# Tokens held with each slot's channels twice and queries made in 32-channel array tiles, in a wavelet attention kernel

**Profile.** One profiled execution on the slowest core, in us unless ns is written; L12 is line 12 of the kernel. 1 busy time (PEld: TensorE's weight loads), 2 busy tenths in 40 slices (PEclk: granted clock), 3 DMA queues, 4 the chain that ended last, 5 costly groups with the idle time before them and its releaser, 6 DMA issues.

```text
span 284.7 us, 14304 instructions; the slowest of 8 cores (279.4 to 284.7 us)
## 1 busy us (share of the span) xinstructions
PE 253.9 (89%) x6072; PEld 212.3 (75%) x6072; DVE 223.4 (78%) x428; ACT 187.9 (66%) x358; POOL 138.6 (49%) x226
## 2 busy tenths in 40 slices
PE   0897779999999999999899999999989999998983
PEld 0786668777687877877787777888778878877872
DVE  2799999999798979765687778567857989994674
ACT  2844687788967687656657777866568777856121
POOL 5273546565634664456246427465646656525000
PEclk9999999999999999999999999999999999999998
DMA  6970000730101010110011222212221422232214
GB/s 146 216 137 2 5 2 5 141 51 15 17 12 24 14 22 12 20 21 15 12 24 37 44 42 39 51 39 50 41 51 33 83 36 30 41 66 34 43 25 148
DMA packets 36970, 13.13 MB, mean 46 GB/s; under 512 B 32075, under 2 KB 34635, under 8 KB 36908
## 3 DMA queue, kind: packets, MB, share of 16 engines
q1 hardware_dynamic: 36908, 12.22, 22.5%
HBM read 6.71 MB, written 4.19 MB: 38 GB/s over the span
## 4 chain that ended last, share of the span: by engine, by line
PE 73%; DVE 9%; issue 5%; SPq 4%; DMA 4%; ACT 3%; POOL 1%; ACTq 0%; DVEq 0%; POOLq 0%
PE ps_out L1323 18%; PE ps_pair L1230 17%; PE ps_score L1259 14%; PE ps_pair L1305 11%; PE ps_score L1276 10%; PE ps_pair L1214 3%; DMA x_rows<-in_x 3%; SPq L517 2%; DVE mixed_fine L699 1%; DVE row_sums L877 1%; ACT prob L1062 1%; DVE high L691 1%; DVE prob L772 1%; DMA x_rows<-fine_out 1%; SPq L444 1%
## 5 line engine op out<-in xcount | busy, mean ns | idle before, releaser
L1323 PE MATMUL ps_out<-w_out,u_t 128*128 128x132 f32 x384 | 63.4, 289 | 1.5 <-ACT u_t L962 0.8
L962 ACT ACTIVATE prob_t<-ps_score 128x1024 f32<-128x1024 f32 (+1 forms) x48 | 44.0, 916 | 28.4 <-PE ps_score L1276 28.3
L770 DVE TENSOR_REDUCE row_max<-ps_score 128x8 f32<-128x512 f32 x72 | 49.3, 685 | 16.5 <-PE ps_score L1259 16.2
L1230 PE MATMUL ps_pair<-z_t,w_score 128*128 128x128 f32 x384 | 56.4, 290 | 1.9 <-issue 1.2
L1259 PEld LDWEIGHTS ps_score<-z_t,q_t 32*64 32x64 f32 x3072 | 39.3, 130 | 21.1 <-issue 20.3
L1323 PEld LDWEIGHTS ps_out<-w_out,u_t 128*128 128x128 f32 x384 | 50.3, 190 | 5.6 <-issue 1.4
L1230 PEld LDWEIGHTS ps_pair<-z_t,w_score 128*128 128x128 f32 x384 | 47.4, 194 | 6.1 <-issue 2.8
L772 DVE TENSOR_TENSOR prob<-ps_score,row_max 128x512 f32<-128x512 f32 x72 | 49.8, 692 | 2.5
L1259 PE MATMUL ps_score<-z_t,q_t 32*64 32x64 f32 (+1 forms) x3072 | 45.8, 229 | 5.0 <-issue 2.1
L1062 ACT ACTIVATE prob<-prob 128x1024 f32<-128x1024 f32 (+1 forms) x48 | 45.0, 937 | 0.9 <-DVE prob L772 0.8
L962 ACT ACTIVATE u_t<-ps_pair 128x512 f32<-128x512 f32 x48 | 28.6, 597 | 21.9 <-PE ps_pair L1305 21.7
(11 more groups left out here) (106 smaller groups left out, 282.8 us busy)
## 6 DMA issues: line engine op xcount, KB each, us to landing
x_rows<-in_x SPq DMA_DIRECT2D x8, 256.0 KB, 7.0
fine<-out_ring SPq DMA_DIRECT2D x48, 32.0 KB, 2.0
x_in<-fine SPq DMA_DIRECT2D x24, 64.0 KB, 3.0
out<-row_diffs SPq DMA_DIRECT2D x4, 256.0 KB, 3.0
fine_out<-out_ring SPq DMA_DIRECT2D x48, 16.0 KB, 1.7
x_rows<-fine_out SPq DMA_DIRECT2D x12, 64.0 KB, 2.7
coarse_rows<-low SPq DMA_DIRECT2D x4, 128.0 KB
x_rows<-high SPq DMA_DIRECT2D x2, 256.0 KB, 5.1
```

Source lines behind the costliest of these rows:

```text
L770: nc.vector.tensor_reduce(most[:, slots], src[:, slots], AX.X, ALU.max).then_inc(s_max, 1)
L962: copy = lambda out, src, scale=1.0: nc.scalar.activation(out, src, ACT.Copy, scale=scale)
L1230: last = mm(out, w_score[:, g.weights, head], tokens, start=True, stop=True)
L1323: last = mm(ps_out[:, head // 2, HEAD_OUT * (head % 2):HEAD_OUT * (head % 2 + 1)], u_t[:, u % 2, PART * head:PART * (head + 1)], w_out[:, ...
```

**Starting point.**

| What | Value |
|---|---|
| Time, median of 3 | 288.81 us (287.72 to 288.82) |
| Span of the profiled execution, slowest core (cores: 279.4 to 284.7) | 284.7 us |
| Busy: PE / PEld | 253.9 us (89%) / 212.3 us |
| Busy: VectorE (DVE) | 223.4 us (78%) |
| Busy: ScalarE (ACT) | 187.9 us (66%) |
| Busy: GpSimd (POOL) | 138.6 us (49%) |
| Chain that ended last | PE 73%, DVE 9%, issue 5%, DMA 4%, ACT 3% |
| Outputs, L1323 | 384 instructions, 63.4 us |
| Queries, L1230 | 384 instructions, 56.4 us |
| Scores, L1259 | 3072 instructions, 45.8 us |
| Attended values, L1305 | 1280 instructions, 37.5 us |
| Transposed probabilities, L1276 | 672 instructions, 31.4 us |

**Task.**

```python
def _axial_mhsa(x, p):
    g, b, wq, bq, wk, bk, wv, bv, wp, bp = p
    scale = KD ** (-0.5)
    for axis in (1, 2):
        X = _layernorm(x, g, b)
        Q = (X @ wq + bq).reshape(B, H, W, HEADS, KD)      # K and V alike; HEADS = 4, KD = 32
        if axis == 1:
            A = softmax(einsum('bqwnd,bkwnd->bwnqk', Q, K) * scale)
            Y = einsum('bwnqk,bkwnd->bqwnd', A, V)
        else:
            A = softmax(einsum('bhqnd,bhknd->bhnqk', Q, K) * scale)
            Y = einsum('bhnqk,bhknd->bhqnd', A, V)
        x = Y.reshape(B, H, W, HEADS * KD) @ wp + bp
    return x

# x: (4, 128, 128, 32) float32
cur, hps = x, []
for _ in range(2):
    w = _dwt2(cur)                       # Haar transform: 4 bands of 32 channels at half the size
    hps.append(w[..., C:]); cur = w[..., :C]
cur = cur + STRENGTH * _axial_mhsa(cur, lp_p)
for l in (1, 0):
    mixed = einsum('gd,bhwdc->bhwgc', mix_ws[l], hps[l] by band)
    att = _axial_mhsa(mixed as 3 * B images, hp_p)
    cur = _idwt2(concatenate([cur, hps[l] + gain * att]))
# then, over the 128 rows: moving average of 25 as trend; rfft of the rest, 64 modes
# times w_real + 1j * w_imag per mode and channel, irfft; trend + filtered
```

**Modification.** Each line's 32 channels are written twice into `z`, side by side, so four transposes instead of two make `z_t`: half r holds the slots 2r and 2r + 1, each on two groups of 32 partitions. The queries use 32 x 64 weights instead of block-diagonal 128 x 128 ones: eight matmuls with 32 channels and 128 columns, on four array tiles, which write both banks of `ps_pair`. The scores then take slot and head pair by partition group, with as many matmuls as before, but twice as many of half the width in coarse row units. The evictions of tokens are 512 wide for 256. On TensorE both halves of a unit's outputs now stand ahead of the tokens' transposes and of the transposed probabilities; before, the second half stood behind the transposed probabilities. The token transposes also wait for the queries' eviction. The setup clears no large `w_score` and copies its parts in fewer pieces.

```diff
--- before.py
+++ after.py
@@ -232,7 +232,7 @@
         w_t = sb("w_t", [PART, 2, 3, 4, CH])
         w_k_diag = sb("w_k_diag", [PART, 2, HEADS, CH])
         wp_diag = sb("wp_diag", [PART, 2, HEADS, CH])
-        w_score = sb("w_score", [PART, 2, HEADS, PART])
+        w_score = sb("w_score", [PART, 2, 2, HALF])
 
 
         w_out = sb("w_out", [PART, 2, HEADS, HEAD_OUT])
@@ -255,9 +255,9 @@
         ln_eps = sb("ln_eps", [PART, 1])
         ones_column = sb("ones_column", [PART, 1])
         x_rstd = sb("x_rstd", [PART, 2, 8])
-        z = sb("z", [PART, 2, PAIR])
+        z = sb("z", [PART, 2, 2 * PAIR])
         values = sb("values", [PART, VALUES, 8, CH])
-        z_t = sb("z_t", [PART, 2, 2 * PART])
+        z_t = sb("z_t", [PART, 2, 4 * PART])
         q_t = sb("q_t", [PART, 2, HEADS * PART])
         prob = sb("prob", [PART, 2, 2 * BLOCK])
         prob_t = sb("prob_t", [PART, 2, 2 * BLOCK])
@@ -582,7 +582,6 @@
 
             nc.gpsimd.memset(w_k_diag[:, :, :, :], 0.0)
             nc.gpsimd.memset(wp_diag[:, :, :, :], 0.0).then_inc(s_diag, 1)
-            nc.gpsimd.memset(w_score[:, :, :, :], 0.0)
             nc.gpsimd.memset(w_out[:, :, :, :], 0.0)
             nc.gpsimd.memset(ln_eps[:, :], LN_EPS)
             nc.gpsimd.memset(ones_column[:, :], 1.0).then_inc(s_zeroed, 1)
@@ -612,7 +611,7 @@
                 pool.wait_ge(s_z, p + 1)
                 if p >= VALUES:
                     pool.wait_ge(s_u, last_unit(p - VALUES) + 1)
-                nc.gpsimd.tensor_tensor(values[:, p % VALUES], lines(z[:, p % 2]), ones_column[:, :].unsqueeze(2).to_broadcast([PART, 8, CH]),
+                nc.gpsimd.tensor_tensor(values[:, p % VALUES], z[:, p % 2].rearrange("p (l d c) -> p l d c", d=2, c=CH)[:, :, 0], ones_column[:, :].unsqueeze(2).to_broadcast([PART, 8, CH]),
                                         ALU.add).then_inc(s_values, 1)
 
             def center_and_square(p):
@@ -637,13 +636,17 @@
                 if p >= 2:
                     pool.wait_ge(s_zt, p - 1)
                     pool.wait_ge(s_values, p - 1)
-                tokens = x_centered[:, :].rearrange("p (s cp c) -> p s cp c", cp=2, c=CH)
-                share = x_rstd[:, p % 2].rearrange("p (s cp) -> p s cp", cp=2)
-                to = z[:, p % 2].rearrange("p (cp s c) -> p s cp c", cp=2, c=CH)
                 if place_of(p)[0].rows:
-                    tokens = source_of(p).rearrange("p (s cp c) -> p s cp c", cp=2, c=CH)
-                    to = z[:, p % 2].rearrange("p (s cp c) -> p s cp c", cp=2, c=CH)
-                nc.gpsimd.tensor_tensor(to, tokens, share.unsqueeze(3).to_broadcast([PART, CHUNK, 2, CH]), ALU.mult).then_inc(s_z, 1)
+                    tokens, share = lines(source_of(p)), x_rstd[:, p % 2]
+                    to = z[:, p % 2].rearrange("p (l d c) -> p l d c", d=2, c=CH)
+                    nc.gpsimd.tensor_tensor(to, tokens.unsqueeze(2).to_broadcast([PART, 8, 2, CH]), share.unsqueeze(2).unsqueeze(3).to_broadcast([PART, 8, 2, CH]),
+                                            ALU.mult).then_inc(s_z, 1)
+                    return
+                tokens = x_centered[:, :].rearrange("p (s cp c) -> p s cp c", cp=2, c=CH).unsqueeze(3)
+                share = x_rstd[:, p % 2].rearrange("p (s cp) -> p s cp", cp=2).unsqueeze(3).unsqueeze(4)
+                to = z[:, p % 2].rearrange("p (cp s d c) -> p s cp d c", cp=2, d=2, c=CH)
+                both = [PART, CHUNK, 2, 2, CH]
+                nc.gpsimd.tensor_tensor(to, tokens.to_broadcast(both), share.to_broadcast(both), ALU.mult).then_inc(s_z, 1)
 
             def sum_of_heads(u):
 
@@ -995,13 +998,16 @@
 
             by_head = lambda a: a.rearrange("p (h c) -> p h c", c=CH)
 
+            def score_weights(st, product):
+
+                copy(w_score[:, st].rearrange("p hp (h2 c) -> p hp h2 c", c=CH),
+                     product.rearrange("p (h2 hp c) -> p hp h2 c", hp=2, c=CH), KD ** -0.5)
+
             def copy_fine_weights():
 
                 act.wait_ge(s_zeroed, 1)
                 act.wait_ge(s_wscore, 1)
-                for part in range(4):
-                    rows = slice(CH * part, CH * (part + 1))
-                    copy(w_score[rows, HIGH, :, rows], by_head(ps_score[rows, 0, 0:PART]), KD ** -0.5)
+                score_weights(HIGH, ps_score[:, 0, 0:PART])
                 copy(high_weights[:, :], ps_score[:, 1, 0:PART]).then_inc(s_wcopy, 1)
 
 
@@ -1019,7 +1025,8 @@
 
                 rows, cols = slice(CH * part, CH * (part + 1)), slice(AUG * part, AUG * part + CH)
                 act.wait_ge(s_wcenter, 2)
-                copy(w_score[rows, LOW, :, rows], by_head(low_weights[rows, 0:PART]), KD ** -0.5)
+                if part == 0:
+                    score_weights(LOW, low_weights[:, 0:PART])
                 copy(w_out[rows, LOW, :, cols], w_centered[rows, LOW]).then_inc(s_wcoarse, 1)
 
             def first_terms(bands, mixed, level, g):
@@ -1044,7 +1051,7 @@
                 act.wait_ge(s_zt, p + 1)
                 if p >= 2:
                     act.wait_ge(s_score, last_unit(p - 2) + 1)
-                nc.scalar.activation(z_t[:, p % 2], ps_u[:, 0:2 * PART], ACT.Identity, bias=1.0).then_inc(s_ztc, 1)
+                nc.scalar.activation(z_t[:, p % 2], ps_u, ACT.Identity, bias=1.0).then_inc(s_ztc, 1)
 
             def copy_queries(u):
 
@@ -1052,8 +1059,7 @@
                 act.wait_ge(s_q, u + 1)
                 if u >= 2:
                     act.wait_ge(s_score, u - 1)
-                copy(q_t[:, u % 2].rearrange("p (w h q) -> p h w q", h=HEADS, q=seg.queries),
-                     ps_q.rearrange("p (h w q) -> p h w q", h=HEADS, q=seg.queries)).then_inc(s_qc, 1)
+                copy(q_t[:, u % 2].rearrange("p (r x) -> p r x", r=2), ps_pair[:, :, 0:2 * PART]).then_inc(s_qc, 1)
 
             def exponentials(u):
 
@@ -1209,25 +1215,31 @@
                 before = first_unit(p) - TOKENS - 2
                 if before > 0:
                     pe.wait_ge(s_uc, before)
+                if before + 4 > 0:
+                    pe.wait_ge(s_qc, min(before + 4, STEPS))
                 for cp in range(2):
-                    cols = slice(PART * cp, PART * (cp + 1))
-                    last = nc.tensor.transpose(ps_u[:, cols], z[:, p % 2, cols], identity)
+                    for r in range(2):
+                        first = 2 * PART * cp + PART * r
+                        last = nc.tensor.transpose(ps_u[:, 2 * PART * r + PART * cp:2 * PART * r + PART * (cp + 1)], z[:, p % 2, first:first + PART], identity)
                 last.then_inc(s_zt, 1)
 
             def queries(u):
 
                 g, p = segment_of(u), pair_with(u)
-                pe.wait_ge(s_ztc, p + 1)
+                pe.wait_ge(s_ztc, max(p + 1, sum(first_unit(k) <= u - 2 + TOKENS for k in range(PAIRS))))
                 if u >= 1:
                     pe.wait_ge(s_qc, u)
                 if u >= 4:
                     pe.wait_ge(s_uc, u - 3)
-                cp = u - first_unit(p)
-                cols = slice(0, 2 * PART) if g.rows else slice(PART * cp, PART * (cp + 1))
-                tokens = z_t[:, p % 2, cols].rearrange("p (w k) -> p w k", k=g.length)[:, :, 0:g.queries]
-                for head in range(HEADS):
-                    out = ps_q[:, PART * head:PART * (head + 1)].rearrange("p (w q) -> p w q", q=g.queries)
-                    last = mm(out, w_score[:, g.weights, head], tokens, start=True, stop=True)
+                cp = 0 if g.rows else u - first_unit(p)
+                for hp in range(2):
+                    for r in range(2):
+                        for s2 in range(2):
+                            place, first = 2 * s2 + r, 2 * PART * r + PART * cp
+                            chans = slice(CH * place, CH * (place + 1))
+                            tokens = z_t[chans, p % 2, first:first + PART * g.chunks].rearrange("p (w k) -> p w k", k=g.length)[:, :, 0:g.queries]
+                            out = ps_pair[HALF * s2:HALF * (s2 + 1), r, 0:2 * PART].rearrange("p (w hp q) -> p hp w q", hp=2, q=g.queries)[:, hp]
+                            last = mm(out, w_score[chans, g.weights, hp], tokens, start=True, stop=True)
                 last.then_inc(s_q, 1)
 
             def scores(u):
@@ -1243,21 +1255,25 @@
                 if u >= 2:
                     pe.wait_ge(s_ptc, u - 1)
 
+                queries_of = q_t[:, u % 2].rearrange("p (r w a) -> p r w a", r=2, a=2 * g.queries)
                 for group in range(g.groups):
                     cp, part = divmod(group, g.parts)
-                    if not g.rows:
-                        cp = u - first_unit(p)
-                    keys = slice(PART * cp + g.length * part, PART * cp + g.length * (part + 1))
-                    for blk in range(max(g.asked // PART, 1)):
-                        to = g.length * part + PART * blk + (PART * cp if g.rows and g.fine else 0)
-
-                        for upper in (cp,) if g.rows and not g.fine else range(2):
```

(38 more changed lines are left out.)

**Predicted.** TensorE was taken to bound the kernel where the change acts. Fine row units +4, fine column +5, coarse column -2.4, coarse row +2.5 and setup 1 to 2 us back sum to +7: 295.5 us, range 287 to 302.

**Effect.** New time over old: 1.126, so slower.

The changed kernel takes 324.10 us (323.44 to 326.16), the kernel before 288.26 us: a ratio of 1.126, 95% interval 1.122 to 1.129, so 36 us slower. The forecast was 295.5 us, 287 to 302. The profiled execution's slowest core spans 324.3 us where before had 284.7; the mean of the eight cores went from 282.8 to 318.3 us.

What follows compares the result with a forecast made beforehand.

Steps and rivals of the forecast that it cites:

- 24 fine column units: Fine column units: about 0.2 us more each, +5 us in all, part hidden where VectorE sets the pace.
- 8 coarse column units: Coarse column units: 0.3 us less each, -2.4 us in all.
- 11 of the 12 fine row units: Fine row units: about 5.05 us each for 4.7, +4 us over 12 units.
- The work of TensorE: TensorE, all units: queries save 22 us, added transposes cost 9 and coarse row scores 3; sum some 10 us smaller.
- The hole behind the attended block: Fine units, before the next scores: waiting for the transposed probabilities' eviction leaves about 0.55 us in each of 36, 20 us.
- The coarse row units: Four coarse row units: doubled score matmuls cost about 0.8 us each, 3 us; net 0.6 more per unit, +2.5 us.
- The setup: Setup: no clearing of large score weights and fewer small evictions give back 1 to 2 us.
- The way to the other side: Next scores: if not waiting for the eviction, TensorE's 10 us come through, 279 us; chance of faster 0.17.

**Why the prediction was wrong, point by point.**

The forecast was 295.5 us in a range of 287 to 302; the kernel took 324.1 for 288.3. The direction and the first mechanism, a hole in front of the scores, were right; the loss forecast, 7 us, was a fifth of the 36 measured. The steps that failed are the price of the coarse row units, and evictions, stalls and a clock that had no term. By part of the kernel (means of the eight cores in us, from a unit's first score to that of the next; the third column is the kernel before with nothing but the new order of TensorE's blocks):

| Part | Before | Order alone | After | Forecast of the change | Measured |
|---|---|---|---|---|---|
| up to the first scores | 23.9 | 23.7 | 24.2 | -1 to -2 | +0.3 |
| 24 fine column units | 115.4 | 120.5 | 127.8 | +5 | +12.3 |
| 8 coarse column units | 38.4 | 39.6 | 37.1 | -2.4 | -1.4 |
| 4 coarse row units | 19.0 | 19.5 | 33.2 | +2.5 | +14.3 |
| 11 of the 12 fine row units | 53.8 | 58.8 | 63.4 | +4 (for 12) | +9.6 |
| the rest | 32.3 | 32.3 | 32.7 | none | +0.4 |

- **The work of TensorE** was forecast right for a granted clock of 1.00. Queries in array tiles, 1.00 us a unit before, were put at 0.55 and took 0.59; two more transposes a pair were put at 0.28 and cost about 0.3. The step from this to time failed: some of the work ran at a granted clock of 0.50 (32.3 us a core for 6.0), TensorE was busy for 252.7 us after and 253.9 before, and the span grew by idle time.
- **The hole behind the attended block** was forecast at 0.55 us in each of 36 fine units, 20 us paid in full, with a fine row unit at 5.05 us. The mechanism is shown: the new order put alone into the kernel before costs 12 us (299.4 us), its scores wait 16.8 us in all for the eviction of the transposed probabilities, and an undisturbed fine row unit takes 5.03 us for 4.66. In the full change the same unit takes 4.89 us. The hole there is 0.35 us, with a second one of 0.25 us, which had no term, in front of the attended values: they wait for the eviction of the tokens, 0.60 us long for the 0.38 of before.
- **The waits for the queries' eviction** had no term: 5.0 us in front of the token transposes, none before, since queries and tokens now each fill both PSUM banks of `ps_pair`. Nor did the forecast ask whether the order could be left alone. With the second half of the outputs put back behind the transposed probabilities in the changed kernel the time was 324.0 us: 12.2 us of waits for the probabilities' eviction and 5.8 of those for the tokens' went, waits for the queries' eviction grew from 5.0 to 16.0 us, and 4.7 us of waits for VectorE's subtraction came in front of the transposed probabilities. The layout asks for a cover of its own, so the holes are a cost of layout and order together, and the order's 12 us in the kernel before are not 12 us that can be had back in the changed one.
- **The coarse row units failed by a factor of more than five.** Twice the score matmuls were put at 3 us, the issue time of the added instructions, and with cheaper queries and more transposes the four units at 2.5 us more; they went from 19.0 to 33.2 us. The same doubling put alone into the kernel before made them 26.3 us and the kernel 7 us slower; leaving half of these scores out of the changed kernel gave back 9.7 us. The cause of most of it is a stall at places 256 instructions apart: TensorE stands 2.30 us in the middle of one block of scores, whose semaphores had all been waited for. When all instructions were shifted by 128, 15.4 of 18.1 us of long stalls still stood at the same place modulo 256. Each core's instruction queue brings packets of 16 KB, one for every 256 instructions of TensorE (54 for 13946, and 49 for 12536 in the kernel before). Of 85 long stalls in the changed kernel, 77 ended 1.15 to 1.65 us after such a packet had ended, and all 83 did in the kernel shifted by 128. By these counts TensorE waits for the packet; what sets when the packet starts stays open. In the four units these stalls come to 7.1 us a core, waits for evictions to 2.1 us, and 13.2 us of the 33.2 ran at a granted clock of 0.50, for none of the three before. In the kernel before the idle time at those places is 2.9 us a core, in the changed one 19.9.
- **The same stalls in fine units** had no term either: 12.7 us a core, for 2.1 before. A fine row unit of the changed kernel has 288 instructions on TensorE for 268, and its steps of 4.89 us stand beside steps of 5.5 to 8.3. That more instructions in less time cause these stalls fits, but no run tried it on the fine units alone. The profile before had the sign, 1.09 us of "issue" inside a block of 64 score matmuls of an early fine row unit:

```profile
208.02 0.70 PE L1259 MATMUL ps_score<-z_t,q_t 32*64 32x64 f32 x38
209.81 0.47 PE L1259 MATMUL ps_score<-z_t,q_t 32*64 32x64 f32 x26 [1.09 <-issue]
```

- **The clock** had no term. The granted clock fell 1.0 us into a stall of 2.30 us and stayed at 0.50 for 6.8 us: its mean was 0.59 over 8 us, where it was 1.00 over the 8 us before, and the queries took 1.06 us for 0.59, the outputs 1.92 for 1.01. Time at that level grew from 6 to 32 us a core. It goes with the long stalls and not with the short holes: with the new order alone there were 16.8 us of holes and 3.8 us at 0.50. How many of the 36 us are the clock's stays open. An estimate from the trace bounds it: at 0.50 the queries took 1.8 times and the outputs 1.9 times as long (1.06 us for 0.59, 1.92 for 1.01), so if nothing took more than twice as long, 26 us more at that level cost at most half of that, 13 us. A filler matmul in the holes in front of the fine scores made the changed kernel 4.6 us faster, with 9 us less at that clock, but it moved the stalls as well.
- **The setup** was to give back 1 to 2 us. The first scores started at 24.2 us for 23.9: nothing.
- **The way to the other side**, 279 us if the scores do not wait for the eviction of the transposed probabilities, did not happen: they waited 12.4 us for it.

The main cause, then, is idle time of TensorE of two kinds of like size: 22.1 us more of waits for ScalarE's evictions (12.4 us on the probabilities, 6.0 on the tokens, 5.0 on the queries, for 1.3 in all before), and 17.0 us more of stalls at places 256 instructions apart (19.9 us for 2.9), where TensorE waits for its next instructions (77 of 85 long ones ended 1.15 to 1.65 us after a packet of them), with a lower clock that follows the longest of them. These are idle times and not prices: with the new order alone some 18 us more of such waits and 3 us more of the stalls made the kernel only 12 us slower, and what each kind costs in the changed kernel was not separated. Against them stand about 10 us of saved matmul time at a granted clock of 1.00 (0.41 us of queries in 48 units, less 0.3 for each of 32 pairs); TensorE's busy time fell by only 4 us (mean of the cores, 253.7 to 249.5), and the lower clock, 32.3 us at 0.50 for 6.0, is the likely reason.

**What to carry to other kernels.**

Before a block of TensorE's work is moved or shortened, look at what its time was covering: an eviction that ended 0.15 us before its next use has no slack, and buffers that come to share banks can ask for a second cover (5.0 us of waits for the queries' eviction, none before). Count small instructions as well as columns: when the 64 score matmuls of four units became 128 of half the width, the kernel before got 7 us slower, by stalls at places 256 instructions apart. In the profile, "issue" idle time inside a block that one set of waits has released is the sign of it (1.09 us before, 2.30 after), and a lower granted clock behind it makes it dearer than its length: 1.4 us more in the queries and outputs behind the stall of 2.30. "Issue" in front of a block can be something else: with the outputs put back, 4.7 us of it was a wait for VectorE, found by the end of its instruction 0.10 us earlier.

**What the runs showed of the hardware that was not expected.**

- TensorE stalled for up to 3.0 us, also in the middle of blocks whose waits were over, at places 256 instructions apart (15.7 of 17.4 us of its idle times of over 0.7 us in the changed kernel). The places stayed at the same number modulo 256 when 128 instructions were put ahead, and 77 of 85 of these stalls ended 1.15 to 1.65 us after a packet of 16 KB on the instruction queue. Most such places cost nothing: idle time of over 0.2 us stood at 165 of 400 of them in the changed kernel and at 39 of 351 in the kernel before.
- The same score products in twice as many instructions of half the width made four units 7.3 us longer (19.0 to 26.3), where their issue at 13 ns for each added pair of weight load and matmul (0.83 us for 64 in a fine unit of the kernel before) would have been 3.3 us; in a block without a stall it was 0.28 us a unit.
- A hole is not paid in full: 0.57 us in front of the scores made a unit 0.37 us longer with the same instructions, since other blocks took less time from start to start. The outputs in one piece took 0.91 us, in two pieces 0.54 and 0.65.
- One stall of 2.3 us was followed by queries of 1.06 us and outputs of 1.92 us at a granted clock of 0.50, 1.4 us more than at 1.00 (0.59 and 1.01). Holes of up to 0.7 us, 16.8 us of them in one kernel, were not followed by more time at 0.50 (3.8 us for 6.0).
